# Two-layer graph network on one core: the high parts of q and k by a tensor-tensor maximum, the edge attention's division by a tensor-tensor product

## The edit

The two high parts of q and k are no longer a `tensor_copy` from float32 to float16, but a `tensor_tensor` that takes the maximum of `qk` with itself and writes float16. The edge attention is no longer scaled by a `tensor_scalar` with a scalar for each partition, but by a `tensor_tensor` product with the same column, broadcast along the row. The values are the same, and so are the places of both in the order and their semaphores.

```diff
                     dve.wait_ge(qk_made, n(t + 3))
-                    nc.vector.tensor_copy(qk_hi[:, pair_buf(t), t % 2, f0:f0 + 2], qk[:, f0:f0 + 2]).then_inc(done, 1)
+                    nc.vector.tensor_tensor(qk_hi[:, pair_buf(t), t % 2, f0:f0 + 2], qk[:, f0:f0 + 2], qk[:, f0:f0 + 2],
+                                            ALU.max).then_inc(done, 1)
...
                     if u >= 1:
                         dve.wait_ge(att_lo_made, n(u))
-                    nc.vector.tensor_scalar(att_norm[:], att[:], att_stat[:, 3:4], None, ALU.mult)\
+                    nc.vector.tensor_tensor(att_norm[:], att[:], att_stat[:, 3:4].to_broadcast([P, S]), ALU.mult)\
                       .then_inc(att_norm_made, 1)
```

## The computation

```python
def reference(x, adj, ...):                       # x 128x128x512, adj 128x128x128, float32
    h = jnp.maximum(_layernorm(x, axis=-1), 0.0)
    x = x + _L0_gnn_ref(h, adj, adj, ...)
    h = jnp.maximum(_layernorm(x, axis=-1), 0.0)
    x = x + _L1_gnn_ref(h, adj, L1_gnn_W, L1_gnn_a)
    return x

# layer 0: 8 heads of 64
    q, k, v = (proj(Wq, bq), proj(Wk, bk), proj(Wv, bv))
    scores = jnp.einsum('bhqd,bhkd->bhqk', q, k) * SCALE
    scores = scores * (adj_matrix + bond_matrix)[:, None, :, :]
    attn = jax.nn.softmax(scores, axis=-1)
    ctx = jnp.einsum('bhqk,bhkd->bhqd', attn, v)
    ...
    return jnp.einsum('bse,fe->bsf', ctx, Wo) + bo

# layer 1
    Wh = jnp.einsum('bsi,io->bso', hidden_state, W)
    e = Wh @ a[:OUT_F, :] + jnp.swapaxes(Wh @ a[OUT_F:, :], 1, 2)
    e = jax.nn.leaky_relu(e, negative_slope=ALPHA)
    attention = jnp.where(adjacent_matrix > 0.5, e, NEG_INF)
    attention = jax.nn.softmax(attention, axis=1)
    return jax.nn.elu(jnp.einsum('bst,bto->bso', attention, Wh))
```

## The kernel as it stood

| | |
|---|---|
| time, median of 3 runs | 2326.33 us (2323.57 to 2328.03) |
| time of the profiled execution | 2324.02 us |
| its span | 2322.1 us |
| busy: TensorE matmul | 2080.5 us (90%) |
| busy: VectorE | 1698.8 us (73%) |
| busy: ScalarE | 1629.6 us (70%) |
| busy: GpSimd | 1413.5 us (61%) |
| granted TensorE clock | 0.99 |

### Profiler output for the unedited kernel

The page is one execution under the profiler, slowest core; times in us unless marked ns, Lnnn a source line. Parts: engine busy times, 40 slices in busy tenths (PEclk is TensorE's granted clock), DMA queues, the critical chain, the costliest instruction groups (busy, mean ns, idle before and its releaser), DMA issues.

```text
span 2322.1 us, 53980 instructions
## 1 busy us (share of the span) xinstructions
PE 2080.5 (90%) x17551; PEld 1249.3 (54%) x17551; DVE 1698.8 (73%) x4152; ACT 1629.6 (70%) x4491; POOL 1413.5 (61%) x1416
## 2 busy tenths in 40 slices
PE   4999999999999999999999999999999999999985
PEld 3555555555555555555555555555555555555552
DVE  6677777777777777777777777777777777777774
ACT  3677777767777767777777777777777777677774
POOL 1556666666666666666666666666666666666663
PEclk9999999999999999999999999999999999999997
DMA  5455454444444444444444444444444444444432
GB/s 171 91 109 113 103 112 108 107 110 110 107 104 111 113 98 113 113 102 112 108 107 111 109 107 103 111 113 99 112 113 102 112 109 107 112 109 108 100 86 59
DMA packets 611640, 249.90 MB, mean 108 GB/s; under 512 B 545040, under 2 KB 561424, under 8 KB 610960
## 3 DMA queue, kind: packets, MB, share of 16 engines
q1 hardware_dynamic: 611600, 249.39, 46.4%
HBM read 81.53 MB, written 33.55 MB: 50 GB/s over the span
## 4 chain that ended last, share of the span: by engine, by line
DVE 37%; ACT 19%; issue 17%; POOL 13%; PE 11%; DVEq 1%; DMA 1%; ACTq 0%; POOLq 0%; SPq 0%
DVE scrap L936 5%; DVE h_parts L895 5%; ACT probs L736 4%; ACT qk L683 4%; ACT h L718 3%; ACT h L779 3%; POOL rstd L421 3%; PE ps_o L519 3%; POOL rstd L468 3%; DVE stats L959 3%; POOL p_parts L459 3%; POOL probs L445 3%; DVE x L1057 3%; DVE qk_hi L905 3%; PE ps_o L522 2%
## 5 line engine op out<-in xcount | busy, mean ns | idle before, releaser
L413 POOL TENSOR_TENSOR qk_lo<-qk,qk_hi 128x512 f16<-128x512 f32 x256 | 311.0, 1234 | 365.9 <-DVE qk_hi L905 365.9
L736 ACT ACTIVATE probs<-probs,neg_max 128x128 f32<-128x128 f32 x1024 | 395.4, 397 | 0.8 <-DVE neg_max L952 0.8
L421 POOL TENSOR_TENSOR rstd<-var_eps,minus_half 128x1 f32<-128x1 f32 x128 | 70.1, 548 | 449.5 <-DVE var_eps L911 449.5
L519 PE MATMUL ps_o<-woT_lo,ctxT_hi 128*128 128x512 f16 x512 | 195.7, 382 | 141.1 <-DVE ctxT_lo L897 141.1
L459 POOL TENSOR_TENSOR p_parts<-probs,p_parts 128x512 f16<-128x512 f32 x256 | 290.9, 1156 | 0.1
L779 ACT ACTIVATE h<-x,shift,rstd 128x512 f32<-128x512 f32 x128 | 104.2, 814 | 240.3 <-DVE shift L919 240.3
L445 POOL TENSOR_TENSOR probs<-probs,row_inv_scaled 128x512 f32<-128x512 f32 x256 | 260.3, 1036 | 3.2 <-DVE row_inv_scaled L1011 3.2
L761 ACT ACTIVATE p_parts<-probs 128x512 f16<-128x512 f32 x256 | 161.3, 630 | 124.9 <-POOL probs L445 124.8
L718 ACT ACTIVATE h<-x_norm,shift,rstd 128x512 f32<-128x512 f32 x128 | 104.2, 814 | 173.1 <-DVE shift L919 173.1
L981 DVE SCALAR_TENSOR_TENSOR leaky<-ps_v_edge,edge_relu 128x128 f32<-128x128 f32 x128 | 37.3, 292 | 236.6 <-ACT edge_relu L694 236.6
L736 ACT ACTIVATION_READ_ACCUMULATOR probs<-probs,neg_max 128x1 f32 x1024 | 202.1, 197 | 0.0
(11 more groups left out here) (131 smaller groups left out, 6420.6 us busy)
## 6 DMA issues: line engine op xcount, KB each, us to landing
x_norm<-in_x SPq DMA_DIRECT2D x128, 256.0 KB, 2.9
x_res<-in_x SPq DMA_DIRECT2D x128, 256.0 KB, 2.9
out<-y SPq DMA_DIRECT2D x128, 256.0 KB, 2.2
adj_sb<-in_adj SPq DMA_DIRECT2D x128, 64.0 KB, 1.8
h1T<-h_parts SPq DMA_TRANSPOSE x128, 3.4
pT<-p_parts SPq DMA_TRANSPOSE x128, 4.5
h2T<-h_parts SPq DMA_TRANSPOSE x128, 3.1
w_raw<-in_WkT SPq DMA_DIRECT2D x1, 1024.0 KB, 5.2
```

Source lines behind the costliest of these rows:

```text
L413: nc.gpsimd.tensor_tensor(qk_lo[at], qk[:, f0:f0 + 2], qk_hi[at], ALU.subtract).then_inc(done, 1)
L519: pe.matmul(dst, a_hi(c), b_lo(c), start=(c == 0), stop=False)
L736: ins = nc.scalar.activation(probs[:, u % 2, h], probs[:, u % 2, h], ACT.Exp, bias=neg_max[:, u % 2, h:h + 1], accum_out=row_sum[:, u % 2, ...
```

## Timing with the edit

Change in run time: +1.9%.

The kernel with the change takes 2369.48 us (median of 4 runs, 2366.84 to 2370.2) against 2325.37 us before (4 runs): 1.0187 times as long, with a 95% interval of 1.0169 to 1.0204. The change makes it slower by 44 us, or 1.7 to 2.0%. The profiled execution of after took 2366.84 us, with a span of 2364.9 us and a granted clock of 0.99, as before.

The account below looks back on a forecast made before the run. No single engine is full; every slot of about 17.4 us runs through in-order VectorE, with GpSimd's queue the other route. 98 slots x 0.4 us + 30 x 0.53 us = 55 us slower: 2381 us, between 2335 and 2425.

Parts of the forecast that it names:

- the route: Through GpSimd: the longer second qk_hi holds qk_lo, so p_parts, exp_h, rstd and the slot end later, about 0.4 us.
- the cast of 421 ns becomes a pass of 688 ns: VectorE's two qk_hi per slot: 0.53 us more ahead of ctxT_lo and att_norm, mostly vanishing in row_inv's 0.84 us wait.
- TensorE, which waits for the low part ctxT_lo behind qk_hi, has slack: On TensorE: it waits for ctxT_lo and so has slack; no loss was priced for it.
- qk_lo ends up to 0.53 us later, and the unstalled slots lose 0.4 us: GpSimd's qk_lo, held by the second qk_hi, delays p_parts, exp_h and rstd: 98 slots x 0.4 us.
- The slack behind qk_lo: Between GpSimd's later qk_lo and the slot's end: some 0.1 us of slack, leaving a loss of about 0.4 us.
- the stalled slots lose the full 0.53 us: Slots where att_norm stalls while qk_lo runs, a quarter of all, have no slack at row_inv: 30 x 0.53 us.
- att_norm gains nothing: VectorE's att_norm as a product of two tensors: the same 0.29 us and the same stalls.
- The rival: Two-tensor forms don't hold GpSimd, nor qk_lo att_norm; 0.94 us stalls go, qk_hi is absorbed: about 2305 us; faster 0.14.

## Afterwards

### Why the prediction was right, and where it was too high

The prediction was 2381 us, within 2335 to 2425: 55 us of loss, of which 39 us in 98 slots where att_norm doesn't stall and 16 us in 30 where it does. The direction and the route held; the loss is 44 us.

**The main cause.** VectorE makes the high parts qk_hi of q and k in two passes a slot, and GpSimd makes the low parts qk_lo from them. The maximum of qk with itself reads two SBUF operands where the cast reads one. While the second qk_hi runs, GpSimd's first qk_lo, already started, is held: it takes 1.54 us, where it took 1.27 us beside the cast and takes 1.15 us beside a one-input pass. It also starts 0.26 us later, behind the longer first qk_hi. From the first qk_hi's start to the end of both qk_lo a slot needed 2.95 us before (1230.29 to 1233.24) and 3.48 us after (1217.61 to 1221.09). Behind them GpSimd's queue has next to no gap, so p_parts ends late. VectorE's exp_h, which also reads two SBUF operands, takes 0.90 instead of 0.68 us beside it; GpSimd's rstd and VectorE's last shift of the slot follow, and they release what starts the next slot's edges.

The test was a kernel whose qk_hi were one-input passes of the same 0.68 us, against one with the maximum; both left the scaling of att_norm out, so that it didn't stall. With one input qk_lo took 1155 ns on average, exp_h 682 ns in the median and the kernel 2321 us; with the maximum they were 1344 ns, 827 ns and 2357 us (2352 us in the profiled execution). Of the 31 us between the profiled executions, 18 us are 0.1 to 0.17 us in every slot, the hold's work. The other 11 or so are seven slots in which TensorE's granted clock fell from 2.4 to 1.2 GHz for 3.4 us, after it had stood idle waiting for ctxT_lo. The kernel with the change has one such slot, so in its 44 us they are 1 us. The longer pass by itself, the one-input kernel against one with the cast (2314 us), costs 6.7 us, net of the cast's own shorter hold.

**Step: the cast of 421 ns becomes a pass of 688 ns.** Right: 685 ns. VectorE's part of it is mostly absorbed, as predicted: row_inv's wait for the exponentials fell from 93.6 to 46.2 us in total.

**Step: TensorE, which waits for the low part ctxT_lo behind qk_hi, has slack.** Not quite. Its o product ends 0.53 us later, and VectorE's x, which reads it, starts up to 0.08 us later in two slots of four. The one-input pass of the same length shows this path alone: against the cast, with att_norm not stalling in either, those two slots took 0.05 and 0.07 us more, the third unstalled slot none.

**Step: qk_lo ends up to 0.53 us later, and the unstalled slots lose 0.4 us.** The delay was right (0.53 us by the two spans above). The loss of a slot was the term that was mis-sized: 0.32, 0.23 and 0.30 us (17.34, 17.34, 17.38 against 17.66, 17.57, 17.68), about 0.28 us x 99 slots = 28 us instead of 39. The slack behind qk_lo was taken as 0.1 us; it was more in two places. att_lo had to wait for ScalarE's att_hi before, which took GpSimd's delay from 0.53 to 0.39 us, and what reached exp_h's end, measured from row_inv's start, was 5.83 - 5.56 = 0.27 us. That GpSimd's queue sets these slots was shown by taking 0.2 us out of it: with att_lo, the low part of the edge attention that GpSimd makes between qk_lo and p_parts, cut to 16 of its 128 columns they fell by 0.2 us each and the kernel to 2347 us.

**Step: the stalled slots lose the full 0.53 us.** They lost 0.61 us (18.12 to 18.73), 28 of them, 17 us. With the maximum alone and att_norm unchanged they took 18.66 us, so 0.54 us are the maximum's, as forecast, and 0.07 us are att_norm's own stall, longer in the two-tensor form. The stall ends with qk_lo, which is 0.53 us later here too. How much of that the second operand makes wasn't tested with the stall in place: no run had the one-input qk_hi beside an att_norm that stalls. 28 + 17 = 45 us, against the 44 us measured.

**Step: att_norm gains nothing.** Right, and it cost a little: changed alone it gave 2326.61 us against 2322.66 us, 1.0015 times as long (1.0005 to 1.0025), with 30 stalls as before. The one form that did escape was a tensor_reduce with one input: no duration over 288 ns.

**The rival, 2305 us if two-tensor forms neither held GpSimd nor waited for it.** It fell with qk_lo's 1369 ns on average and att_norm's longest 1299 ns. It also priced the end of the stalls too high, at 21 us (by its own 0.94 us for each of 30 stalls it would even be 28 us): with the stalls gone and the cast kept, the kernel took 2314 us and gained 8 us.

The Trainium skill (SBUF — State Buffer, Who interferes with whom) states that a VectorE instruction with two SBUF inputs contends with a GpSimd instruction that reads SBUF, and that tensor_reduce on trn2 never contends. The runs agree with both: in two kernels that differed in this form alone, qk_lo took 1344 ns on average beside the maximum and 1155 ns beside the reduce.

### What to carry to other kernels

A slower form of VectorE does not by that leave GpSimd alone: here the cast of 421 ns held GpSimd's qk_lo for 0.1 us, the maximum of 685 ns for 0.4 us, and the one-input reduce of 677 ns not at all. Count the SBUF inputs, and look at the durations of GpSimd's instructions that run beside it. Where VectorE and GpSimd work on each other's results, a longer pass can be nearly free on the engine that runs it and still cost on the other, so follow the other engine's queue to the next place where the two meet. Price a stall by the slot with and without it, not by its duration: here 0.94 us of stall were worth 0.28 us. And before a difference of two runs is put down to one cause, compare their slots one by one: here 11 of 31 us sat in seven slots with a lower clock.

### What wasn't expected of the hardware

A tensor_scalar on only 128x8 elements waits too: row_inv_scaled took 172 ns (171 to 173) before and a median of 422 ns after, because qk_lo, now later, was still running; with the one-input qk_hi it was back at 0.17 us. Both directions show in this kernel: VectorE holds up GpSimd (qk_lo, and rstd beside exp_h), and GpSimd holds up VectorE (att_norm, row_inv_scaled, exp_h).

TensorE's clock fell in slots that looked like their neighbours. With the maximum and an att_norm that doesn't stall, TensorE stood idle for 1.9 to 2.1 us before the o product in the first slot of each turn; in seven of these 28 slots the granted clock then went from 2.4 to 1.2 GHz for 3.4 us, at 1.6 us a slot. With the cast and 1.2 us of idle time there it never did so in the loop; with the change and 2.0 us it did so once. What decides it isn't shown.

att_norm's stall is a matter of less than 0.1 us: in a stalled slot before, att_norm started 0.98 us behind the end of the second qk_hi (1213.26 to 1214.24), in the next, where it didn't stall, 0.90 us (1231.04 to 1231.94). The pattern, one slot in four, kept through the change: the two intervals are 0.99 and 0.90 us there, since att_norm and the qk_lo that it meets moved together.
